# Attention block over sixteen batches: a loop with registers written out as straight code

**Profiler page.** One profiled execution on the slowest core, in us unless ns is written; L12 is line 12 of the kernel. 1 busy time (PEld: TensorE's weight loads), 2 busy tenths in 40 slices (PEclk: granted clock), 3 DMA queues, 4 the chain that ended last, 5 costly groups with the idle time before them and its releaser, 6 DMA issues.

```text
span 3558.1 us, 77277 instructions
## 1 busy us (share of the span) xinstructions
PE 3471.5 (98%) x24640; PEld 2523.3 (71%) x24640; DVE 2792.0 (78%) x3473; ACT 2062.7 (58%) x3985; POOL 1627.2 (46%) x2762
## 2 busy tenths in 40 slices
PE   6999999999999999999999999999999999999998
PEld 5777777677677776777777777777777777777775
DVE  5878878788787787878878787787877878788776
ACT  5556556565565665655555656555556556565563
POOL 4355444444454454444535445444444444454452
PEclk9999999999999999999999999999999999999999
DMA  4778778777787877777777777777877778787776
GB/s 127 190 182 190 184 181 192 178 189 182 182 190 176 189 184 186 184 178 192 178 188 184 182 189 182 183 182 184 191 175 183 186 179 191 175 189 186 178 179 169
DMA packets 255884, 648.50 MB, mean 182 GB/s; under 512 B 73872, under 2 KB 73872, under 8 KB 255376
## 3 DMA queue, kind: packets, MB, share of 16 engines
q1 hardware_dynamic: 254224, 638.35, 75.5%
q10 hardware_dynamic: 1152, 4.19, 0.3%
HBM read 71.84 MB, written 33.55 MB: 30 GB/s over the span
## 4 chain that ended last, share of the span: by engine, by line
PE 91%; issue 3%; POOL 2%; ACT 2%; DVE 1%; SPq 1%; DMA 0%; POOLq 0%; ACTq 0%
PE pv_ps L411 26%; PE s_ps L381 21%; PE c_ps L451 7%; PE c_ps L452 6%; PE c_ps L453 6%; PE c_ps L434 4%; PE c_ps L462 4%; PE c_ps L463 3%; PE c_ps L464 3%; PE c_ps L436 3%; PE c_ps L435 3%; PE pv_ps L392 2%; PE s_ps L484 2%; ACT staged L531 1%; SPq L344 1%
## 5 line engine op out<-in xcount | busy, mean ns | idle before, releaser
L644 DVE TENSOR_REDUCE neg_max<-s_ps 128x1 f32<-128x1024 f32 x1024 | 1205.1, 1218 | 674.6 <-PE s_ps L381 674.3
L513 ACT ACTIVATE probs<-s_ps,neg_max 128x1024 f32<-128x1024 f32 x1024 | 1143.5, 1117 | 978.6 <-DVE neg_max L644 974.9
L627 DVE STREAM_TRANSPOSE turned<-probs 128x1024 f32<-128x1024 f32 x1024 | 1231.9, 1227 | 47.2 <-ACT probs L513 7.0
L411 PE MATMUL pv_ps<-probs_t,v 128*64 128x256 f32 x8192 | 1000.6, 386 | 9.8 <-DMA probs_t<-turned 9.8
L411 PEld LDWEIGHTS pv_ps<-probs_t,v 128*64 128x64 f32 x8192 | 545.8, 137 | 347.1 <-issue 117.2
L451 PE MATMUL c_ps<-h_hi,w_hi 128*128 128x256 f32 x2048 | 606.7, 296 | 10.2 <-POOL h_lo L754 6.4
L452 PE MATMUL c_ps<-h_lo,w_hi 128*128 128x256 f32 x2048 | 579.4, 283 | 0.0
L453 PE MATMUL c_ps<-h_hi,w_lo 128*128 128x256 f32 x2048 | 579.1, 283 | 0.0
L531 ACT ACTIVATE staged<-c_ps,qk_bias 64x256 f32<-64x256 f32 x1024 | 479.9, 469 | 18.6 <-PE c_ps L453 5.3
L451 PEld LDWEIGHTS c_ps<-h_hi,w_hi 128*128 128x128 f32 x2048 | 391.1, 191 | 102.7 <-issue 96.4
L767 POOL CAST qh_e<-staged 128x256 fp32r<-128x256 f32 x256 | 102.4, 400 | 643.8 <-ACT staged L531 643.8
(11 more groups left out here) (71 smaller groups left out, 5187.4 us busy)
## 6 DMA issues: line engine op xcount, KB each, us to landing
probs_t<-turned SPq DMA_DIRECT2D x4096, 128.0 KB, 2.3
x_res<-in_x SPq DMA_DIRECT2D x128, 256.0 KB, 2.7
result<-x_res SPq DMA_DIRECT2D x128, 256.0 KB, 2.0
x_next<-in_x SPq DMA_DIRECT2D x120, 256.0 KB, 2.7
probs_t<-in_L_conv_qkv_w ACTq DMA_DIRECT2D x4, 768.0 KB, 8.9
turned<-in_x SPq DMA_DIRECT2D x4, 512.0 KB, 12.9
probs_t<-in_L_conv_proj_w ACTq DMA_DIRECT2D x4, 256.0 KB, 13.8
v_bias<-in_L_conv_qkv_b SPq DMA_DIRECT2D x1, 256.0 KB, 16.9
```

The lines of the kernel that those rows point to most:

```text
L411: last = nc.tensor.matmul(pv_ps[side][CH * par:CH * (par + 1), 0, :], v_sb[:, ring_of(i, parity), CH * chunk:CH * (chunk + 1)], p_t[:, par ...
L513: nc.scalar.activation(probs[k % 2][:, :], s_ps[k % 2][:, :], ACT.Exp, bias=neg_max[:, k % 4:k % 4 + 1], accum_out=row_sum[:, (k // HALF) ...
L627: nc.vector.transpose(dst, probs[k % 2][:, :].rearrange("p (k b j) -> p k b j", k=CHUNKS, b=QUADS)).then_inc(probs_turned, 1)
L644: nc.vector.tensor_reduce(neg_max[:, k % 4:k % 4 + 1], s_ps[k % 2][:, :], AX.X, ALU.max, negate=True).then_inc(max_ready, 1)
```

**Timings so far.**

| | before |
|---|---|
| time, median of 3 | 3559.65 us (3553.75 to 3564.28) |
| profiled execution, its own time | 3560.03 us |
| its span in the profile | 3558.1 us |
| granted TensorE clock, mean | 0.995 |
| TensorE busy (matmuls) | 3471.5 us, 98% |
| VectorE busy | 2792.0 us, 78% |
| ScalarE busy | 2062.7 us, 58% |
| GpSimd busy | 1627.2 us, 46% |
| instructions in the profile | 77277 |
| queue of the moves, share of 16 DMA engines | 75.5% |

**Task.**

```python
def _qkv_attention(qkv):
    bs, length, width = qkv.shape
    ch = width // (3 * N_HEADS)
    q, k, v = jnp.split(qkv, 3, axis=-1)
    scale = 1.0 / np.sqrt(np.sqrt(ch))
    q = (q * scale).reshape(bs * N_HEADS, length, ch)
    k = (k * scale).reshape(bs * N_HEADS, length, ch)
    v = v.reshape(bs * N_HEADS, length, ch)
    weight = jnp.einsum('btc,bsc->bts', q, k)
    weight = jax.nn.softmax(weight.astype(jnp.float32), axis=-1).astype(qkv.dtype)
    a = jnp.einsum('bts,bsc->btc', weight, v)
    return a.reshape(bs, length, -1)
...
xf = x.reshape(b, -1, c)
h = _group_norm(xf, norm_scale, norm_bias)     # 32 groups of 16 channels
qkv = h @ qkv_w + qkv_b                        # 512 -> 1536
h = _qkv_attention(qkv)
h = h @ proj_w + proj_b                        # 512 -> 512
return (xf + h).reshape(b, *spatial, c)
```

**Change tried.** The loop is taken out. Each engine's list of slots now stands seventeen times and a quarter behind one another, for b = -1 to 15 and the tail, and every b is a number when the kernel is built, so each wait is against a constant. The helper that computed a count from the register, with one more wait between the computing and the wait itself, goes with it: its 15 uses become the plain wait, which leaves out counts of zero or less. Instructions that work on data, their order, tiles and transfers are the same.

```diff
 def within(n, count):
-    return not isinstance(n, int) or 0 <= n < count
+    return 0 <= n < count
...
 def at_least(engine, sem, count):
-    if not isinstance(count, int) or count > 0:
+    if count > 0:
         engine.wait_ge(sem, count)
...
-        def batches(engine, slot):
-            for b in (-1, 0):
+        def batches(slot):
+            for b in range(-1, BATCHES):
                 for k in range(SPB):
                     slot(b, k)
-            with engine.Fori(1, BATCHES - 1) as b:
-                for k in range(SPB):
-                    slot(b, k)
-            for k in range(SPB):
-                slot(BATCHES - 1, k)
             for k in range(16):
                 slot(BATCHES, k)
...
-        def at_least_aside(engine, sem, count):
-            if isinstance(count, int):
-                return at_least(engine, sem, count)
-            engine.compute_val(count)
-            engine.wait_ge(const_made, 2)
-            engine.wait_ge(sem, count)
...
             def move_half(b, k):
...
-                at_least_aside(sp, probs_turned, HALF * half + HALF)
-                at_least_aside(sp, pv_done, half - 1)
+                at_least(sp, probs_turned, HALF * half + HALF)
+                at_least(sp, pv_done, half - 1)
...
             def split_qk(b, k, n):
...
-                at_least_aside(pool, qk_staged, done + 1)
+                at_least(pool, qk_staged, done + 1)
...
             def widen_inverse(b, k):
...
-                at_least_aside(pool, inv_ready, half + 1)
-                at_least_aside(pool, inv_full, half)
+                at_least(pool, inv_ready, half + 1)
+                at_least(pool, inv_full, half)
...
-            batches(pool, slot)
+            batches(slot)
```

More of the change, by code:

```diff
@@ L47, in within @@
 def within(n, count):
-    return not isinstance(n, int) or 0 <= n < count
+    return 0 <= n < count
 def before_start(b):
-    return isinstance(b, int) and b == -1
+    return b == -1
 def at_least(engine, sem, count):
-    if not isinstance(count, int) or count > 0:
+    if count > 0:
         engine.wait_ge(sem, count)
@@ L263, in await_bank @@
                 bb = b + (i - back) // len(units)
-                if isinstance(bb, int) and bb < -1:
+                if bb < -1:
                     return
@@ L318, in load_x_tile @@
                 if within(b, BATCHES - 1):
-                    at_least_aside(sp, xt_full, BLOCKS * (b + 1) + u)
+                    at_least(sp, xt_full, BLOCKS * (b + 1) + u)
                     sp.dma_start(x_next[:, :], x_t[b + 1, u]).then_inc(xs_loaded, 16)
@@ L324, in load_residual @@
                 if within(h, N_BLOCKS):
-                    at_least_aside(sp, stored, 16 * h)
+                    at_least(sp, stored, 16 * h)
                     sp.dma_start(x_res[:, :], x_t[b + n // BLOCKS, n % BLOCKS]).then_inc(x_loaded, 16)
@@ L330, in store @@
                 if within(h, N_BLOCKS):
-                    at_least_aside(sp, out_ready, h + 1)
+                    at_least(sp, out_ready, h + 1)
                     sp.dma_start(out_t[b + n // BLOCKS, n % BLOCKS], x_res[:, :]).then_inc(stored, 16)
@@ L361, in slot @@
                     load_x_tile(b, STAT_SLOTS.index(k - 2) + 1)
-            batches(sp, slot)
+            batches(slot)
             sp.wait_ge(stored, 16 * N_BLOCKS)
@@ L425, in large @@
                         return
-                    if isinstance(h, int) and h == 0 and part == 0:
+                    if h == 0 and part == 0:
                         pe.wait_ge(w_ready, 2 * KT)
@@ L505, in _ @@
             pe.wait_ge(const_made, 2)
-            batches(pe, slot)
+            batches(slot)
         @block.scalar
@@ L595, in _ @@
                 act.dma_start(pw_stage[t], proj_w[t * P:(t + 1) * P, :]).then_inc(pw_loaded, 16)
-            batches(act, in_steps(step))
+            batches(in_steps(step))
         @block.vector
@@ L709, in statistics @@
                 if k == AGGREGATE_SLOT:
-                    at_least_aside(dve, bn_done, BLOCKS * (nb + 1))
+                    at_least(dve, bn_done, BLOCKS * (nb + 1))
                     for t in range(KT):
@@ L725, in statistics @@
                                                    ALU.add, ALU.add).then_inc(group_taken, 1)
-            batches(dve, in_steps(step))
+            batches(in_steps(step))
         @block.gpsimd
@@ L746, in split_h @@
                 g = made_pair(b, k)
-                at_least_aside(pool, v_full, 2 * g)
+                at_least(pool, v_full, 2 * g)
                 for n in range(2):
@@ L750, in split_h @@
                     h = xt_sb[:, (k // 16 + 1) % PPB, part, :]
-                    at_least_aside(pool, xt_normed, 2 * g + n + 1)
+                    at_least(pool, xt_normed, 2 * g + n + 1)
                     nc.gpsimd.tensor_copy(h_hi[:, part, :], h).then_inc(h_rounded, 1)
@@ L770, in split_qk @@
                 last.then_inc(qk_rounded, 1)
-                at_least_aside(pool, qk_rounded, done + 1)
+                at_least(pool, qk_rounded, done + 1)
                 if n < KT:
@@ L784, in split_attn @@
                     return
-                at_least_aside(pool, attn_scaled, half + 1)
-                at_least_aside(pool, proj_full, BLOCKS * b + n // 2)
+                at_least(pool, attn_scaled, half + 1)
+                at_least(pool, proj_full, BLOCKS * b + n // 2)
                 nc.gpsimd.tensor_copy(attn_hi[:, side, :], attn[:, :]).then_inc(attn_rounded, 1)
@@ L805, in add_bias @@
                     return
-                at_least_aside(pool, x_loaded, 16 * (h + 1))
+                at_least(pool, x_loaded, 16 * (h + 1))
                 nc.gpsimd.tensor_tensor(x_res[:, :], x_res[:, :], p_bias[:, :], ALU.add).then_inc(residual_ready, 1)
```

**After the run.** The kernel now needs 1.4% less time.

The straight kernel takes 3505.96 us (median of 4 runs, 3504.35 to 3506.66), the kernel before took 3556.7 us beside it (3551.74 to 3564.28). The ratio is 0.9855 with a 95% interval of 0.9835 to 0.9875: faster, by 50.7 us.

A forecast was written before the change was run, and what follows sets the result against it. The prediction took TensorE to bound the kernel, busy 3471.5 of 3558.1 us. Jumps, 32.6 us, plus the widened inverse, 2 us, made 34.6 us off 3559.65: 3525 us, range 3517 to 3540.

The forecast's parts named there:

- the 32.6 us of idle TensorE before the first scores of a batch: At a slot's first scores matmul (L381): 13 gaps are the loop's jumps back; removing them takes 32.6 us off.
- idle time was taken as the whole price of a halt: At the 13 jumps: only TensorE's idle 32.6 us was counted, as no matmul, transfer or order of work changes.
- what the other engines' cheaper waits buy: At the widened inverse from GpSimd: half of TensorE's 4.5 us over 15 waits goes, 2 us; elsewhere slack leaves little.
- a long straight stream would starve TensorE: Instruction fetch falls behind beside the probabilities' moves: 2.5 us stalls at 26 places, 3592 us; slower at all: 0.03.
- a stretch of 209 us with TensorE busy for 208.86: Batch 0, taken as straight code with the same moves and no stall: evidence against TensorE stalling on fetch.
- The bytes of instructions fetched: Instruction queues: the loop was already fetched anew, so 5.96 MB should stay about the same, under one per cent of DMA time.

**Why the change took 51 us off, and why the forecast saw only 35.**

Lined up matmul by matmul, the two traces differ by 53.8 us; the parts below are of that sum.

**The main cause is TensorE's own halt at each jump back of the loop: 33.5 of 53.8 us.** The forecast read the 32.6 us of idle TensorE before the first scores of a batch, in 13 gaps, as the 13 jumps of a loop of 14 passes, and took them off. That step was right. With TensorE alone in straight code and the four other engines still looping, the gaps were gone and the kernel took 3522.39 us, 35 us less than before; with TensorE alone in the loop nothing was gained (3560.39 us). With two batches per pass the jumps fell from 13 to 6, the idle time of the halts from 32.6 to 16.3 us, and the time to 3533.99 us. By the records the halt is a fetch of TensorE's own instructions: in all 32 taken branches of the three kernels in which TensorE loops, one 16 KB block of them came in, and the branch ended 1.30 to 1.70 us after it had landed. No run had the jump without the fetch, so the two were not told apart by a test.

**The step that failed first: idle time was taken as the whole price of a halt.** The forecast set TensorE's gain at its idle time and held its busy time fixed, since no matmul changed. But busy time fell by 17.5 us, and 8.6 us of it are matmuls that had run at 1.2 GHz behind 5 of the 13 halts. Of the rest, lined up, 4.0 us stand before the widened inverse, 0.9 us at the halts and some 4 us in small places, all of it counted as busy time and not as waits. The straight kernel has no half clock between 260 and 3400 us. That idle time brings it, and not the jump, is shown by straight code with 13 pauses of 2.56 us put in: half clock behind 10 of them, 14.6 us, and 3552.38 us, as slow as the loop. With pauses of 1.65 us there was none, and the kernel took 3527.89 us, the straight time plus the pauses. The Trainium skill ("TensorE: Matmul & The Clock Gate", section "What's actually happening") lists 1.2 GHz as the clock of an idle TensorE; the trace agrees in the level, with a granted clock of 0.50 behind the halt at 2227 us. It could have been seen before the run. The mean clock was 0.995, and this stretch of the kernel before, with one jump in it, was at 0.98 (us, busy us of TensorE, its weight loads, VectorE, ScalarE and GpSimd, granted clock, DMA share, GB/s):

```profile
2540.00:2750.00 210.00, 206.74 (x1459) 150.33 (x1459) 166.71 (x209) 120.94 (x234) 93.48 (x157) 0.98 0.77 182
```

**The step that was mis-sized: what the other engines' cheaper waits buy.** The forecast gave 2 us, half of the 4.5 us that TensorE was listed as waiting for the widened inverse from GpSimd, since the other engines have slack. It was 6.9 us. Of the 15 waits listed, 14 are in the loop, one for each batch and 0.26 or 0.27 us long. The lined-up traces show the inverse late at five places of each looped batch, 70 in all, by 0.04 to 0.21 us each; the other 56 were too short for the list. The fifteenth wait, of 0.8 us, stands in straight code and stayed. With GpSimd and the others in straight code and TensorE in the loop 0.2 us of the 6.9 was left, with TensorE straight and GpSimd looping all of it. Which part of GpSimd's work on a computed wait (the arithmetic or the extra wait) does it was not tried. A further 4.8 us lie in small places elsewhere, and what makes them stays open.

**The rival, that a long straight stream would starve TensorE, did not come.** The forecast priced it at 3592 us and argued against it from a stretch of 209 us with TensorE busy for 208.86, which it took for the straight code of the first batch. That was misread: the loop's first pass begins at 262 us, so only 31 us of the stretch, from 231 us on, are straight code. The argument holds all the same, as all 13 waits that nothing released come behind jumps and none lies in the straight code before 262 us. TensorE has no such wait in the new trace, and is busy 209.93 of 210 us in a typical stretch. The bytes of instructions fetched fell from 5.96 to 4.33 MB, where the forecast expected the same.

So the sum should have been 33.5 (halts) + 8.6 (half clock) + 6.9 (inverse) + 4.8 (rest) = 53.8 us. The forecast's 34.6 us lack 19.2 of it: 8.6 of half clock, 4.9 of inverse, 4.8 in small places and 0.9 at the halts. The two profiled spans differ by 53.6 us, the medians by 50.7.

**What to carry to other kernels.**

In a kernel that TensorE bounds, a loop's main price is one halt of TensorE per jump back (here 2.6 us, on the mean) plus what the clock loses behind it (8.6 us over 13 halts), so count the jumps, not the instructions, and put more work into a pass where full straight code is too long: two batches per pass gave 23 of 51 us. Price an idle gap of TensorE by its length and by the granted clock of the stretch behind it. Where several engines loop, take them all out: straight code for TensorE alone left 16 of the 51 us, and for all but TensorE it gave nothing. A list of waits that leaves out short ones hides delays that repeat: here 56 of 70.

**What the runs showed of the hardware that was not expected.**

- The length of a halt differs with what goes on beside it. With SyncE jumping as well, 159 to 181 packets of the moves start in a branch, and it lasts 3.69 to 4.53 us. With SyncE running on in straight code, 369 to 396 packets start, the block of instructions starts 1.9 to 2.7 us into the branch instead of 1.0 to 1.5, and it lasts 4.20 to 5.01 us. Taking the other engines out of the loop made TensorE's idle time at a jump longer, from 2.5 to 2.9 us on the mean. That the packets of the moves hold the block back fits, but was not tested.
- Only two engines stand long at a jump. TensorE's branch lasts 3.69 to 4.53 us, and SyncE starts its next instruction 2.9 to 4.4 us behind its branch; for ScalarE and VectorE that is 0.9 us, for GpSimd 0.3 us.
- A gap of 1.99 us was once enough for half clock behind it, with two batches per pass, and in straight code pauses of 3.03 us were not enough in 4 of 13 places; over 13 equal pauses of 2.56 us it came 10 times. The length of the gap alone does not decide; what else does was not tried.
- Halts of the engines hide each other. SyncE's late load cost TensorE 8.5 us in 11 waits as soon as TensorE did not halt itself, and nothing before.
